# Sixteen layer norms of x placed beside the scan of the first weight, with four input buffers

### Which function is being tuned?

```python
def _quantize(w):
    gamma = jnp.mean(jnp.abs(w))
    return jnp.clip(jnp.round(w / (gamma + EPS)), -1.0, 1.0)
def _bitlinear(x, w):
    return jnp.matmul(x, _quantize(w).T)
def ffn(x, w1, w2, w3):               # w1, w2: 5632 x 2048, w3: 2048 x 5632
    x1, x2 = _bitlinear(x, w1), _bitlinear(x, w2)
    return _bitlinear(jax.nn.sigmoid(x1) * x2, w3)

x = x + 0.5 * ffn(layernorm(x), w1, w2, w3)
x = x + attention(layernorm(x), Wq, Wk, Wv, Wo)      # 16 heads, 4 kv heads, causal, rope
x = x + 0.5 * ffn(layernorm(x), w1, w2, w3)
```

### What does the change do?

All sixteen tiles of x are normalised in the first stage. The square root for tile t follows the absolute sum number 2 + 5t/2 (rounded down) on ScalarE, and tile t - 1 is copied to HT just ahead of it. x has four buffers instead of two; the two new ones lie where the sigmoid tiles SIG come later. SyncE asks for x tile t + 4 right after weight tile LN1_AT[t] + 6, once tile t has been normalised. The threshold's matmul and the first up-projection wait for all sixteen tiles, and the interleaved norms of group 0 are gone from all four engines.

```diff
@@ -211,7 +211,7 @@
 
 
     HT = at("HT", 0, DC * S, BF16)
-    XIN = [at("XIN%d" % i, 64 + 8 * i, D, F32) for i in range(2)]
+    XIN = [at("XIN%d" % i, kb, D, F32) for i, kb in enumerate((64, 72, 182, 190))]
     HB = [at("HB%d" % i, 80 + 4 * i, D, BF16) for i in range(2)]
     HIDST = [at("HIDST%d" % i, 64 + 4 * i, 4 * TT, BF16) for i in range(5)]
     XR = [at("XR%d" % i, 64 + 8 * i, 4 * 512, F32) for i in range(3)]
@@ -317,7 +317,7 @@
     s_gred = sem("s_gred")
     s_gmm = sem("s_gmm")
     s_thr = sem("s_thr")
-    s_x = sems("s_xin", 2)
+    s_x = sems("s_xin", 4)
     s_lnag = sem("s_lnag")
     s_lnsq = sem("s_lnsq")
     s_lnn = sem("s_lnn")
@@ -479,6 +479,8 @@
     LN_AT = (8, 16, 24, 32)
     LN2_AT = (6, 8, 10, 12)
 
+    LN1_AT = tuple(2 + (5 * t) // 2 for t in range(T128))
+
     def stores_in_slot(n_all, n_slots, s):
         return 16 * len(range(s, n_all, n_slots))
 
@@ -519,9 +521,9 @@
                 e.dma_start(out=WS[j.slot][:, :], in_=src[j.m][j.i, :, :]).then_inc(s_ws[j.slot], 16)
 
     def sync_x(e, t):
-        if t >= 2:
-            e.wait_ge(s_lnn, t - 1)
-        e.dma_start(out=XIN[t % 2][:, :], in_=x_in[t * P:(t + 1) * P, :]).then_inc(s_x[t % 2], 16)
+        if t >= 4:
+            e.wait_ge(s_lnn, t - 3)
+        e.dma_start(out=XIN[t % 4][:, :], in_=x_in[t * P:(t + 1) * P, :]).then_inc(s_x[t % 4], 16)
 
     def sync_sigload(e, n):
         if n < 4:
@@ -570,19 +572,16 @@
             e.dma_start(out=d[:, :], in_=s_[:, :]).then_inc(s_const, 16)
         sync_x(e, 0)
         sync_x(e, 1)
-        k = 0
-        for j in jobs_at("G", 0, 0):
+        for k, j in enumerate(jobs_at("G", 0, 0)):
             if before[j] is not None:
                 e.wait_ge(s_g, nth[before[j]])
             e.dma_start(out=WS[j.slot][:, :], in_=src[0][j.i, :, :]).then_inc(s_ws[j.slot], 16)
-            k += 1
-            if k in (4, 6):
-                sync_x(e, k // 2)
+            if k in (0, 1):
+                sync_x(e, k + 2)
+            if k - 6 in LN1_AT and LN1_AT.index(k - 6) + 4 < T128:
+                sync_x(e, LN1_AT.index(k - 6) + 4)
         for g in range(FG):
             for tt in range(NTT):
-                if g == 0 and tt < NTT - 1:
-                    for u in range(TSUB):
-                        sync_x(e, (tt + 1) * TSUB + u)
                 sync_ws(e, "A", g, tt)
         for n in range(3):
             sync_sigload(e, n)
@@ -781,13 +780,11 @@
             e.wait_ge(s_ys[i], stores_in_slot(NPASS, 3, i))
 
 
-    def pe_ln2(e, L, stg, war=None):
+    def pe_ln2(e, L, stg):
 
         e.wait_ge(s_lnn, L + 1)
         for b in range(2):
-            if war is not None:
-                e.wait_ge(war[0], war[1])
-            elif L > 0:
+            if L > 0:
                 e.wait_ge(s_lnev, 2 * (L - 1) + b + 1)
             for k in range(8):
                 t = e.transpose(PSX[b][:, k * 128:(k + 1) * 128],
@@ -796,10 +793,8 @@
 
     def pe_thr(e, m):
         e.wait_ge(s_gred, m + 1)
-        if m == 0:
-            e.wait_ge(s_lnev, 2 * TSUB)
-        else:
-            e.wait_ge(s_lnev, 2 * T128)
+        e.wait_ge(s_lnev, 2 * T128)
+        if m > 0:
             e.wait_ge(s_thr, 2 * m)
         e.matmul(PSW32[:, 0:1], ones[:, :], G3[:, m:m + 1], start=True, stop=True).then_inc(s_gmm, 1)
 
@@ -937,16 +932,12 @@
 
     def prog_pe(e):
         e.wait_ge(s_const, NCONST)
-        for t in range(TSUB):
+        for t in range(T128):
             pe_ln2(e, t, HB[t % 2])
         pe_thr(e, 0)
+        e.wait_ge(s_lnev, 2 * T128)
         for g in range(FG):
             for tt in range(NTT):
-                if g == 0:
-                    if tt > 0:
-                        for t in range(tt * TSUB, (tt + 1) * TSUB):
-                            pe_ln2(e, t, HB[t % 2], (s_thr, 2) if t == TSUB else None)
-                    e.wait_ge(s_lnev, 2 * TSUB * (tt + 1))
                 pe_up(e, g, tt)
                 if g == 9 and tt == 0:
                     pe_thr(e, 1)
@@ -1136,13 +1127,14 @@
 
     def prog_act(e):
         e.wait_ge(s_const, NCONST)
-        k = 0
-        for j in jobs_at("G", 0, 0):
+        for k, j in enumerate(jobs_at("G", 0, 0)):
             act_gamma(e, j)
-            k += 1
-            if k in (4, 6, 8, 10):
-                act_sqrt(e, k // 2 - 2)
-                act_ln2(e, k // 2 - 2, HT3, k // 2 - 2)
+            if k in LN1_AT:
+                t = LN1_AT.index(k)
+                if t > 0:
+                    act_ln2(e, t - 1, HT3, t - 1)
+                act_sqrt(e, t)
+        act_ln2(e, T128 - 1, HT3, T128 - 1)
         act_thr(e, 0)
         for g in range(FG):
             for tt in range(NTT):
@@ -1154,10 +1146,6 @@
                     e.wait_ge(s_up, i + 1)
                     e.activation(out=SIG[n % 4][:, fi * TT:(fi + 1) * TT], in_=BANK[i % 6],
                                  func=AF.Sigmoid).then_inc(s_sig, 1)
-                if g == 0 and tt < NTT - 1:
-                    for t in range((tt + 1) * TSUB, (tt + 2) * TSUB):
-                        act_sqrt(e, t)
-                        act_ln2(e, t, HT3, t)
                 if g == 9 and tt == 0:
                     act_thr(e, 1)
                 act_jobs(e, "A", g, tt)
@@ -1243,9 +1231,9 @@
         dve_ln_apply(e, L, XN[:, :], HN[L % 2])
 
     def dve_ln_x(e, t):
-        e.wait_ge(s_x[t % 2], 16 * (t // 2 + 1))
-        dve_ln_stats(e, t, XIN[t % 2][:, :])
-        dve_ln_apply(e, t, XIN[t % 2][:, :], HB[t % 2])
+        e.wait_ge(s_x[t % 4], 16 * (t // 4 + 1))
+        dve_ln_stats(e, t, XIN[t % 4][:, :])
+        dve_ln_apply(e, t, XIN[t % 4][:, :], HB[t % 2])
 
     def dve_thr(e, m):
         e.wait_ge(s_g, g_end[m])
@@ -1331,15 +1319,12 @@
                                op0=ALU.mult, op1=ALU.add).then_inc(s_ores, 1)
 
     def prog_dve(e):
-        for t in range(TSUB):
+        for t in range(T128):
             dve_ln_x(e, t)
         dve_thr(e, 0)
         dve_quantise(e, "G", 0, 1)
         for g in range(FG):
             for tt in range(NTT):
-                if g == 0 and tt < NTT - 1:
-                    for t in range((tt + 1) * TSUB, (tt + 2) * TSUB):
-                        dve_ln_x(e, t)
                 if g == 9 and tt == 0:
                     dve_thr(e, 1)
                 dve_quantise(e, "A", g, tt)
```

### What does the profiler show before the change?

One profiled execution on the slowest core, in us unless ns is written; L12 is line 12 of the kernel. 1 busy time (PEld: TensorE's weight loads), 2 busy tenths in 40 slices (PEclk: granted clock), 3 DMA queues, 4 the chain that ended last, 5 costly groups with the idle time before them and its releaser, 6 DMA issues.

```text
span 5272.6 us, 67714 instructions; the slowest of 8 cores (5244.1 to 5272.6 us)
## 1 busy us (share of the span) xinstructions
PE 4768.1 (90%) x24022; PEld 2236.8 (42%) x24022; DVE 1561.3 (30%) x2849; ACT 1348.0 (26%) x1841; POOL 747.8 (14%) x872
## 2 busy tenths in 40 slices
PE   0389999999989999968989877899999999999999
PEld 0144444444433444434444434344444444444444
DVE  1442322466750100134555566311011101100000
ACT  5444432100001210044556677211001101100000
POOL 0000000011110000234444644200000000000000
PEclk9889999999999999989999989999999999999999
DMA  8677674767789996333424111432332242233223
GB/s 278 227 250 274 257 261 176 271 237 271 267 305 330 322 306 200 120 116 109 164 96 144 58 63 43 168 96 84 108 124 90 77 141 96 84 110 106 77 87 104
DMA packets 251973, 883.30 MB, mean 168 GB/s; under 512 B 27136, under 2 KB 27264, under 8 KB 207744
## 3 DMA queue, kind: packets, MB, share of 16 engines
q1 hardware_dynamic: 205248, 710.14, 40.3%
q0 software_dynamic: 46400, 168.84, 8.1%
HBM read 726.83 MB, written 152.04 MB: 167 GB/s over the span
## 4 chain that ended last, share of the span: by engine, by line
PE 79%; DMA 8%; issue 4%; DVE 3%; ACT 3%; SPq 2%; DVEq 0%; POOL 0%; ACTq 0%; POOLq 0%
PE PSF L819 15%; PE PSF L1014 8%; PE PSF L1010 8%; PE PSF L1036 8%; PE PSG L819 7%; PE PSG L860 5%; PE PSF L977 5%; PE PSG L1036 4%; PE PSG L1010 4%; PE PSG L1014 4%; DMA WS<-w 3%; PE PSG L889 3%; DMA WR<-Qw 2%; PE PSG L977 2%; PE PSG L931 2%
## 5 line engine op out<-in xcount | busy, mean ns | idle before, releaser
L819 PE MATMUL PSF<-HT,WR 128*128 128x512 bf16 x3776 | 831.2, 381 | 7.6 <-DVE WR L1280 4.8
L819 PEld LDWEIGHTS PSF<-HT,WR 128*128 128x128 fp8e4 x3776 | 370.8, 98 | 457.8 <-issue 16.7
L977 PE MATMUL PSF<-WR,HID 128*128 128x512 fp8e4 x1936 | 495.1, 384 | 33.9 <-DMA WR<-Qw 29.2
L1036 PE MATMUL PSF<-W3R,HID 128*128 128x512 fp8e4 x1848 | 472.6, 379 | 0.0
L1014 PE MATMUL PSF<-HFM,W 128*128 128x512 bf16 x1888 | 426.8, 379 | 0.0
L1010 PE MATMUL PSF<-HFM,W 128*128 128x512 bf16 x1888 | 426.7, 379 | 0.0
L819 PE MATMUL PSG<-HT,WR 128*128 128x512 bf16 x1856 | 411.4, 380 | 1.3 <-ACT HT L1063 1.3
L712 POOL TENSOR_SCALAR PP<-PP,rs 128x1024 bf16<-128x1024 bf16 (+7 forms) x384 | 338.8, 891 | 462.2 <-DVE rs L1303 460.7
L1094 ACT ACTIVATE PP<-SSB,mxn 128x128 bf16<-128x128 f32 (+15 forms) x256 | 307.1, 1200 | 41.7 <-DVE rs L1303 40.2
L1202 ACT ACTIVATE SIG<-PSF 128x512 bf16<-128x512 f32 x118 | 70.5, 597 | 931.9 <-PE PSF L1010 931.8
L977 PEld LDWEIGHTS PSF<-WR,HID 128*128 128x128 bf16 x1936 | 190.1, 99 | 271.8 <-issue 54.8
(11 more groups left out here) (109 smaller groups left out, 4996.0 us busy)
## 6 DMA issues: line engine op xcount, KB each, us to landing
WS<-w SPq DMA_DIRECT2D x255, 1024.0 KB, 9.4
W<-Qw SPq DMA_DIRECT2D x352, 256.0 KB, 2.9
WR<-Qw SPq DMA_DIRECT2D x176, 256.0 KB, 15.8
W3R<-Qw SPq DMA_DIRECT2D x176, 256.0 KB, 2.9
XN<-R SPq DMA_DIRECT2D x32, 1024.0 KB, 5.9
WA<-Qwq SPq DMA_DIRECT2D x64, 512.0 KB, 3.4
WA<-Qwo SPq DMA_DIRECT2D x64, 512.0 KB, 5.6
Qw<-WR POOLq DMA_DIRECT2D x88, 256.0 KB, 6.1
```

The source lines that it names most:

```text
L819: mm = e.matmul(BANK[i % 6], w[:, k * 128:(k + 1) * 128], HT[:, k * S + tt * TT:k * S + (tt + 1) * TT], start=(k == 0), stop=(k == DC - 1))
L977: mm = e.matmul(bk[u], HID[:, f0 + u * 128:f0 + (u + 1) * 128], WR[L % 8][:, fi * 512:(fi + 1) * 512], start=(fg == 0 and fi == 0), stop=( ...
L1036: mm = e.matmul(bk[u], HID2[:, f0 + u * 128:f0 + (u + 1) * 128], W3R[L % 8][:, fi * 512:(fi + 1) * 512], start=(fg == 0 and fi == 0), stop ...
```

### How long did it take before?

| | before |
|---|---|
| median of 3 runs | 5275.49 us |
| the profiled execution, its own time | 5274.14 us |
| its span on the slowest core (core 2) | 5272.6 us |
| spans of the eight cores | 5244.1 to 5272.6 us |
| PE busy (matmuls) | 4768.1 us (90%) |
| DVE busy | 1561.3 us (30%) |
| ACT busy | 1348.0 us (26%) |
| chain that ended last: PE / DMA / issue / DVE / ACT | 79 / 8 / 4 / 3 / 3% |

### What did the forecast say?

Loading was taken to bound the first stage, norms between token blocks group 0. A first matmul 17 us later and a shorter group 0 ended it near 258 instead of 322.4 us; these 64 us kept gave 5211 us, range 5196 to 5234.

### What happened to the run time?

The kernel now needs 0.99% less time.

| | before | after |
|---|---|---|
| median of 4 executions | 5272.73 us | 5222.27 us |
| ratio after / before, 95% interval | | 0.9901 (0.9887 to 0.9916) |
| the profiled execution, its own time | 5274.14 us | 5221.49 us |
| its span on the slowest core | 5272.6 us (core 2) | 5219.7 us (core 3) |
| spans of the eight cores | 5244.1 to 5272.6 us | 5202.0 to 5219.7 us |

By these medians the kernel became 50.5 us faster, 1.0%; the 5275.49 us given ahead of the prediction is the median of the first three of the four executions before. In some executions of every kernel one die (four of the eight cores) or both ran at a lower clock: each median above still counts one such execution (without it they are 5269.97 and 5221.49 us, 48.5 apart), while the ratio and all other numbers here come from executions and dies without it.

A forecast was written before the change was run, and what follows sets the result against it.

The forecast's parts named there:

- Group 0: Up-projection's first group: 16.5 us for its first block, 3 x 13.8 for the others, ending near 258 us against 322.4.
- The start: First stage: twelve more x tiles, 37 us of loading; last weight tile near 190 us, first matmul near 200, 17 later.
- The holes of the first 50 us: Early first stage: loads at 192 instead of 345 GB/s while SyncE waited for x; closing them was put at 22 us.
- ScalarE and DVE did have room: First stage: both engines can take the added norms, as DMA stays at the end of every wait there.
- the copy ahead of the threshold: End of the first stage: one more copy to HT stands ahead of the threshold, 2 us.
- The first block: First token block of group 0: paced by the quantisation, 16.5 us, against 13.8 for each of the others.
- The fall to the other side: First stage: waits at twelve x loads each empty the queues for 6 us; 72 us use up the gain, ending near 5283.
- the gain should stay to the end: After group 0: PE is busy throughout with DMA at 0.73, so the 64 us gained should last to the kernel's end.

### Why was the prediction right, and where it was off?

The prediction gave 5211 us, 64 us less than before, and the kernel came to 5222.27, 50.5 less. The main cause of the gain is that the twelve norms between the token blocks of the first group no longer stop TensorE. One norm is a ring of square root, normalised tile, transposes and copy of 5.27 us through three engines, and in the kernel before four of them in a row stood in each of three pauses of 26.8, 24.7 and 24.5 us. Group 0 fell from 139.7 to 57.1 us on the slowest cores, and the first stage, bound by loads, took the same norms in under them for 20.3 us more. That the place of the norms cost time, and not the work alone, is shown by the kernel that kept all loads and norms of before and only made the norms beside the matmuls: 26 us less. The loads of x in group 0 were a small part: the kernel that left out those twelve loads was 6 us faster in one execution, and 2.6 as the mean of the cores.

- The start: the last weight tile was to land near 190 us and the first matmul to come near 200, 17 us later. It landed at 194.0, and the first matmul came at 203.05 us on the slowest core, 20.3 later. Between 20 and 180 us the loads ran at 336 to 346 GB/s, 341 between 50 and 190, where 345 had been taken for all of the stage, and the first 10 us moved 134 GB/s. On this point the Trainium skill, "HBM Reference", section "Specifications (TRN2)", gives about 358 GB/s for each core when both of a pair load; the 341 GB/s of this stage are 5% under it.
- The holes of the first 50 us were put at 22 us, from 192 against 345 GB/s on the slowest core. The term was too large for two reasons. The changed kernel moved 297 GB/s there and not 345, which makes 15 us by the same sum; and four cores of the kernel before had 212 to 221 GB/s, not 192. With the early requests of four tiles alone, the first matmul came 10.8 us earlier as the mean of the cores, at a loading rate 2% lower, and the kernel ended 10.4 us earlier.
- Group 0 was put at 58 us and took 57.1; its end was put at 258 us, and it came at 260.2. ScalarE and DVE did have room in the first stage, and the copy ahead of the threshold cost 1.83 us, put at 2. These sizes held.
- One reading behind them did not. The first block was put at 16.5 us because the quantisation paces it; it took 15.7, and quantisation does not pace it. Once the block has begun, no wait for a quantised tile shows in it, neither before nor after the change: the one such wait, 4.8 and 4.3 us, lies ahead of its first matmul. What makes the block longer than 13.8 us is that its first matmuls are slow: after the change, on core 3, their weights are loaded 0.42 to 0.43 us apart, while 64 matmuls in 13.81 us are 0.216 each.

```profile
203.43 0.15 PEld L814 LDWEIGHTS PSF<-HT,WR 128*128 128x128 fp8e4 x1 [0.28 <-issue]
203.85 0.15 PEld L814 LDWEIGHTS PSF<-HT,WR 128*128 128x128 fp8e4 x1 [0.27 <-issue]
204.28 0.15 PEld L814 LDWEIGHTS PSF<-HT,WR 128*128 128x128 fp8e4 x1 [0.28 <-issue]
```

That is twice the distance, as behind the first pause of the kernel before (226.33, 226.76 and 227.18 us), where the granted clock had fallen to the lower level; here the clock column says 1.00. That the size of this term came out nearly right is luck.
- The fall to the other side, a queue that empties at each request of x, was put at 6 us for each. With nothing in flight behind the request it was 6.8 us, and the kernel became slower than before, 5320 us. With six tiles in flight it did not happen, nor with three.
- The step that missed: "the gain should stay to the end". On the slowest cores 62.2 us were had at the end of group 0 and 52.9 at the end of the kernel. Some of this is the choice of the core: in the kernel before, group 0 ended between 311.7 and 322.7 us, with the slowest core at 322.4. As the mean of the cores 57.3 us were had at the end of group 0 (317.3 against 260.0), 55.8 at the end of the up-projection and 48.4 at the end of the kernel. The last 7.3 were given back 1.1 in the pause behind the up-projection, 2.7 in the first down-projection and 3.5 between it and the second block. These stages differ by more from core to core (647.6 to 658.8 and 1261.0 to 1274.6 us in the kernel before) than between the kernels. With the changed kernel measured once more they were 657.4 and 1269.0 us. The cause was not isolated by any run and stays open.
- The slowest core stands for more than its kernel: in the kernel before the first matmul came at 176.2 to 177.9 us on four cores and at 182.3 to 183.1 on the other four, with the slowest of all among the latter. The changed kernel has 201.6 to 204.0. A sum made on the slowest core of before counts 2.3 us less for the later start than the mean of the cores does, and 4.9 us more for the gain at the end of group 0.

A small part is ScalarE's tables. Up to 420 us the kernel before loads its function tables eight times, the changed one twice, 1283 ns each; one load stood in each pause of group 0, 3.8 us of the 76. The Trainium skill, "ScalarE: Activation LUTs", section "What ACT_TABLE_LOAD costs", gives about 1283 ns; the trace agrees.

### What carries over to other kernels?

Look for work that goes round several engines in a ring, and measure the distance from one turn to the next: if it stands between two stretches of the bounding engine, its full length is lost, however little each engine is busy, and it belongs under a stage that something else bounds. Where one engine issues all loads in order, place each request that must wait with several loads still in flight ahead of it; a lead of three tiles instead of none was worth 84 us here, while two buffers of x were enough for it. In a chain of waits a load is counted from its issue, so read the idle time of the engine behind it before pricing a prefetch: 21.5 us in the chain were 6.6 us of waiting, and 2.6 to 6 in the time. And make a sum on more than one core: the slowest of eight had one of the latest starts and nearly the longest group 0.

### What did the hardware show that was not expected?

- The granted clock of TensorE fell where it waited for norms, and the matmuls behind a pause paid for it: 32 matmuls took 8.42 us behind the first pause and 6.91 later in the same kernel. In all of group 0 that made 5.8 us of three blocks (15.34, 15.80 and 16.12 us instead of 13.81 each). With the norms inside the blocks the clock over group 0 was 0.85 instead of 0.73, and in the changed kernel 1.00, although the first matmuls of its first block stood twice as far apart as the later ones.
- The same sort of load ran between 100 and 150 us at 330 to 337 GB/s on all cores of two kernels, and at 338 to 341 in a third kernel measured beside them (on the four cores read); the changed kernel had 339 to 343, and 336 to 340 when measured once more. No run says what sets it.
- The second feed-forward block took 1843.9 us on every core of the kernels before and after, and 1840.4 on the twelve cores read of the two kernels with all norms in the first stage and two buffers. Its program is the same in all of them; the 3.5 us stay unexplained.
